# Interaction tower on one core: leftover field pairs as six 64-wide blocks in three half-columns, second-half field stages two at a time, and a new order table

## What was changed

The six pairs among four neighbouring fields a, b, c, d fill three blocks of 128 x 256 rather than four: one block of 64 x 128 weights and four blocks of 64 x 64 weights. The second slot of a left item is used in its first half only, and VectorE and the selector matmul take only that half. No zero padding of weights is left, so two memsets go, and the single weights are loaded to other places, eight of them from the queue of SyncE. In the second half of the batch one F step transposes two stages into one slot, and one ScalarE copy of 128 x 512 takes it out. The table ORDER is new as a whole; by its letters 75 reductions are on ScalarE, 39 on VectorE, 14 on GpSimd, where they were 76, 37 and 15. The rest of the table is cut from the diff here.

```diff
--- before.py
+++ after.py
@@ -32,20 +32,20 @@
 
 
 ORDER = """
...
 """
 
 
@@ -126,10 +126,11 @@
     for s in ITEMS:
         if s[0] == "left":
             m, (q, r) = s[1], at[s]
-            for odd in range(2):
-                runs.append([pair(2 * m - 2 + odd, 2 * m), 2, 0, 32 * (q + odd) + r, 1 - odd])
-                runs.append([pair(2 * m - 2 + 2 * odd, 2 * m - 1 + 2 * odd), 1, 0, 32 * (q + odd) + r + 1 - odd, odd])
-                empty.append((q + odd, r + odd))
+            a, b, c, d = range(2 * m - 2, 2 * m + 2)
+            runs.append([pair(b, c), 2, 0, 32 * q + r, 1])
+            runs += [[pair(i, j), 1, 0, 32 * (q + z) + r + e, 0]
+                     for i, j, z, e in ((a, d, 0, 0), (a, b, 0, 1), (a, c, 1, 0), (c, d, 1, 1))]
+            empty += [(q + 1, r), (q + 1, r + 1)]
     for i, (g, first) in columns_of_rows().items():
         row, left = pair(i, 4 * g), FIELDS - 4 * g
         while left:
@@ -236,7 +237,8 @@
 
     def loads_of(r):
 
-        return sum(max(RANGES[r], 2 * (i // 2 + 1)) < RANGES[r + 1] for i in range(FIELDS - 2))
+        mixed = sum(max(RANGES[r], 2 * (i // 2 + 1)) < RANGES[r + 1] for i in range(FIELDS - 2))
+        return mixed + (RANGES[r + 1] - RANGES[r]) // 4
 
     def range_of(m):
         return max(r for r in range(len(RANGES) - 1) if RANGES[r] <= 2 * m)
@@ -336,9 +338,12 @@
         def _(sp):
             sp.dma_start(ids_sb[:], ids.rearrange("(t p) f -> p t f", p=P)).then_inc(ids_loaded, 16)
             for r in range(len(RANGES) - 1):
-                for i in range(FIELDS - 2):
+                for i in range(FIELDS):
                     j = max(RANGES[r], 2 * (i // 2 + 1))
                     k = RANGES[r + 1] - j
+                    if i % 4 == 2 and RANGES[r] <= i < RANGES[r + 1]:
+                        sp.dma_start(single_weights[0:64, i // 4, 1, :], w[pair(i, i + 1), :, :]
+                                     ).then_inc(weights_loaded[r], 16)
                     if k > 0:
                         sp.dma_start(weights[64 * (i % 2):64 * (i % 2) + 64, place(i, j):place(i, j) + k, :],
                                      w[pair(i, j):pair(i, j) + k, :, :].rearrange("p k l -> k p l")
@@ -392,11 +397,10 @@
         @block.scalar
         def _(act):
             act.dma_start(dense_raw[:], dense_ctx.rearrange("(t p) d -> p t d", p=P)).then_inc(dense_loaded, 16)
-            act.wait_ge(singles_cleared, 3)
+            act.wait_ge(singles_cleared, 1)
             for m in range(MS):
-                i = 2 * m
-                to = single_raw if m % 2 else single_weights
-                act.dma_start(to[0:64, m // 2, 1, :], w[pair(i, i + 1), :, :]).then_inc(singles_loaded, 16)
+                i, to = 4 * (m // 2), single_raw[0:64, m // 2, 1, :] if m % 2 else single_weights[0:64, m // 2, 0, :]
+                act.dma_start(to, w[pair(i, i + 3 if m % 2 else i + 1), :, :]).then_inc(singles_loaded, 16)
             act.dma_start(b1_sb[:], b_top1.rearrange("(t p) -> p t", p=P),
                           allow_slow_non_contiguous=True).then_inc(small_loaded, 16)
             act.dma_start(b2_sb[:], b_top2.rearrange("(t p) -> p t", p=P),
@@ -412,8 +416,10 @@
                 if s[0] == "fields":
                     h, m = s[1:]
                     wait_filled(act, s)
-                    nc.scalar.activation(e_pairs[:, m, HALF * h:HALF * h + HALF], slot(s)[:, 0:HALF], ACT.Copy
-                                         ).then_inc(fields_ready, 1)
+                    nc.scalar.activation(
+                        e_pairs[:, m:m + 1 + h, HALF * h:HALF * h + HALF],
+                        slot(s)[:, 0:HALF * (1 + h)].rearrange("p (m b) -> p m b", b=HALF), ACT.Copy
+                    ).then_inc(fields_ready, 1 + h)
                 elif s[0] == "reduce" and REDUCERS[s[1]] == "act":
                     u = s[1]
                     wait_product(act, *of_unit(u))
@@ -457,8 +463,6 @@
             nc.vector.memset(selector[:], 0.0).then_inc(constants_ready, 1)
             nc.vector.memset(zeros[:], 0.0).then_inc(constants_ready, 1)
             nc.vector.memset(identity[:], 0.0).then_inc(constants_ready, 1)
-            nc.vector.memset(single_weights[0:64, :, 0, :], 0.0).then_inc(singles_cleared, 1)
-            nc.vector.memset(single_weights[64:128, :, 1, :], 0.0).then_inc(singles_cleared, 1)
             nc.vector.memset(single_raw[0:64, :, 0, :], 0.0).then_inc(singles_cleared, 1)
             dve.wait_ge(constants_ready, 3)
             nc.vector.memset(selector[0:64, 31:32], 1.0).then_inc(constants_ready, 1)
@@ -487,10 +491,13 @@
                     else:
                         for odd in range(2):
                             wait_filled(dve, s, odd)
+
+                            c = 1 if what == "left" and odd else 2
                             nc.vector.tensor_tensor(
-                                to[:, 2 * odd:2 * odd + 2, :], slot(s, odd).rearrange("p (c b) -> p c b", c=2),
+                                to[:, 2 * odd:2 * odd + c, :],
+                                slot(s, odd).rearrange("p (c b) -> p c b", c=2)[:, 0:c, :],
                                 of[:, m - 1:m + 1, :] if what == "left" and not odd else
-                                of[:, m:m + 1, :].broadcast_to((P, 2, HALF)), ALU.mult).then_inc(products_ready, 1)
+                                of[:, m:m + 1, :].broadcast_to((P, c, HALF)), ALU.mult).then_inc(products_ready, 1)
                 elif s[0] == "duo":
                     h, g = s[1], DUOS[s[2]][0]
 
@@ -558,7 +565,7 @@
                 if before == "singles":
                     pe.wait_ge(singles_turned, 1)
                 elif before[0] == "fields":
-                    pe.wait_ge(fields_ready, MS * before[1] + before[2] + 1)
+                    pe.wait_ge(fields_ready, MS * before[1] + before[2] + 1 + before[1])
                 elif before[0] == "dense_1":
                     wait_h1(*before[1:])
                 elif before[0] == "dense_2":
@@ -575,6 +582,11 @@
                 return nc.tensor.matmul(slot(s, odd)[:, HALF * c:HALF * c + HALF],
                                         weights_of.rearrange("k p l -> k (p l)"), fields, start=True, stop=True)
 
+            def tile(s, odd, j, weights_of, fields):
+
+                return nc.tensor.matmul(slot(s, odd)[64 * j:64 * j + 64, 0:HALF], weights_of, fields,
+                                        start=True, stop=True)
+
             def pair_weights(i, j):
                 half = 64 * (i % 2)
                 return weights[half:half + 64, place(i, j):place(i, j) + 2, :]
@@ -589,13 +601,15 @@
             for s in STEPS:
                 if s[0] == "fields":
                     h, m = s[1:]
-                    x = MS * h + m
                     free_slot(slot_at[s])
-                    for t in range(TILES):
-                        pe.wait_ge(fields_gathered[x % GATHER_RING][t], 16 * 2 * (x // GATHER_RING + 1))
-                        last = nc.tensor.transpose(
-                            slot(s)[:, P * t:P * t + P],
-                            gathered[:, t, x % GATHER_RING, :, :].rearrange("p f k -> p (f k)"), identity[:])
+                    for stage in range(1 + h):
+                        x = MS * h + m + stage
+                        for t in range(TILES):
+                            at = HALF * stage + P * t
+                            pe.wait_ge(fields_gathered[x % GATHER_RING][t], 16 * 2 * (x // GATHER_RING + 1))
+                            last = nc.tensor.transpose(
+                                slot(s)[:, at:at + P],
+                                gathered[:, t, x % GATHER_RING, :, :].rearrange("p f k -> p (f k)"), identity[:])
                     last.then_inc(slot_filled, 1)
                 elif s[0] == "item" and ITEMS[s[2]][0] == "quad":
                     h, (_, m, v) = s[1], ITEMS[s[2]]
@@ -615,15 +629,16 @@
                     pe.wait_ge(weights_loaded[range_of(m)], 16 * loads_of(range_of(m)))
                     pe.wait_ge(singles_turned, 1)
                     pe.wait_ge(fields_ready, x + 1)
-                    of = e_pairs[:, m - 1, HALF * h:HALF * h + HALF]
+                    first, second = (e_pairs[:, k, HALF * h:HALF * h + HALF] for k in (m - 1, m))
+                    a, b, c = 2 * m - 2, 2 * m - 1, 2 * m
                     for odd in range(2):
                         free_slot(slot_at[s, odd])
-                    for odd in range(2):
-                        block(s, odd, 1 - odd, pair_weights(2 * m - 2 + odd, 2 * m), of[64 * odd:64 * odd + 64, :])
-                    second = e_pairs[64:128, m, HALF * h:HALF * h + HALF]
-                    for odd, single in enumerate((of[0:64, :], second)):
-                        block(s, odd, odd, single_weights[64 * odd:64 * odd + 64, g, :, :], single
-                              ).then_inc(slot_filled, 1)
+
+                    tile(s, 0, 1, single_weights[0:64, g, 0, :], first[0:64, :])
```

(27 more changed lines are left out.)

## What the kernel has to compute

```python
e = stack([tbl_f[ids[:, f]] for f in range(32)], axis=1)      # [512, 32, 64]
# for the 496 pairs i < j of the 32 fields:
z[b, p] = sum_kl e[b, i, k] * w[p, k, l] * e[b, j, l]         # w: [496, 64, 64]
h = concatenate([z, dense_ctx], axis=1)                       # [512, 496 + 16]
h = maximum(h @ W_top1 + b_top1, 0)                           # [512, 512]
h = maximum(h @ W_top2 + b_top2, 0)                           # [512, 256]
y = h @ W_top3                                                # [512, 1]
```

## The kernel as it stood

| | |
|---|---|
| median of 3 runs (us) | 226.64 (226.25 to 226.88) |
| profiled execution (us) | 226.67, span 224.8 |
| TensorE matmul busy (us) | 201.5 (90%) |
| VectorE busy (us) | 175.4 (78%) |
| ScalarE busy (us) | 164.6 (73%) |
| GpSimd busy (us) | 153.9 (68%) |
| chain that ended last | PE 83%, POOL 8%, issue 3%, DMA 3% |

### One profiled run, no edit

One profiled execution on the slowest core, in us unless ns is written; L12 is line 12 of the kernel. 1 busy time (PEld: TensorE's weight loads), 2 busy tenths in 40 slices (PEclk: granted clock), 3 DMA queues, 4 the chain that ended last, 5 costly groups with the idle time before them and its releaser, 6 DMA issues.

```text
span 224.8 us, 5447 instructions
## 1 busy us (share of the span) xinstructions
PE 201.5 (90%) x1504; PEld 131.9 (59%) x1504; DVE 175.4 (78%) x214; ACT 164.6 (73%) x1265; POOL 153.9 (68%) x223
## 2 busy tenths in 40 slices
PE   0007799999999999999999999999999999999996
PEld 0005455465676666666666667676785777765583
DVE  7000246759999999999999999999998999999210
ACT  0022100029999999999999999999999989999311
POOL 4777777777777777777777777777773886867000
DMA  3899999997321331111111111111100000000000
GB/s 66 170 198 197 206 177 210 201 206 178 71 61 40 82 71 31 29 28 29 23 35 26 29 25 32 23 31 26 29 7 4 0 6 0 0 1 3 3 0 0
DMA packets 40921, 14.36 MB, mean 64 GB/s; under 512 B 37819, under 2 KB 38331, under 8 KB 40892
## 3 DMA queue, kind: packets, MB, share of 16 engines
q1 hardware_dynamic: 33916, 9.51, 22.8%
q0 software_dynamic: 4096, 4.20, 9.6%
q10 hardware_dynamic: 2880, 0.30, 1.2%
HBM read 14.00 MB, written 0.00 MB: 62 GB/s over the span
## 4 chain that ended last, share of the span: by engine, by line
PE 83%; POOL 8%; issue 3%; DMA 3%; DVE 1%; ACT 0%; DVEq 0%
PE slots L575 27%; PE slots L636 27%; PE z_ps L664 13%; POOL gathered L369 8%; PE slots L596 5%; PE slots L688 3%; PE slots L703 3%; PE slots L694 3%; DMA gathered<-in_tbl,ids_sb 2%; DMA ids_sb<-in_ids 1%; PE slots L711 1%; DVE rows L507 1%; DVE products L484 1%; PE slots L677 1%; PE z_ps L654 0%
## 5 line engine op out<-in xcount | busy, mean ns | idle before, releaser
L369 POOL DMA_INDIRECT gathered<-in_tbl,ids_sb x128 | 121.1, 946 | 40.1 <-issue 36.3
L423 ACT ACTIVATE rows<-rows 128x64 f32<-128x64 f32 x608 | 145.5, 246 | 2.7 <-DVE rows L507 2.6
L423 ACT ACTIVATION_READ_ACCUMULATOR rows<-rows 128x1 f32 x608 | 116.8, 192 | 0.0
L507 DVE TENSOR_TENSOR rows<-slots,gathered 128x1024 f32<-128x1024 f32 x60 | 70.8, 1213 | 4.3 <-PE slots L636 4.1
L636 PE MATMUL slots<-weights,e_pairs 64*128 64x256 f32 x512 | 65.9, 388 | 0.5 <-DVE rows L507 0.2
L575 PE MATMUL slots<-e_pairs,weights 64*128 64x256 f32 x448 | 64.7, 412 | 0.6 <-ACT e_pairs L415 0.6
L484 DVE TENSOR_TENSOR products<-slots,e_pairs 128x1024 f32<-128x1024 f32 x47 | 56.5, 1214 | 9.4 <-PE slots L575 9.4
L636 PEld LDWEIGHTS slots<-weights,e_pairs 64*128 64x128 f32 x512 | 48.0, 186 | 14.2 <-issue 10.4
L575 PEld LDWEIGHTS slots<-e_pairs,weights 64*128 64x128 f32 x448 | 42.4, 196 | 20.1 <-issue 16.4
L490 DVE TENSOR_TENSOR products<-slots,e_pairs 128x512 f32<-128x512 f32 x34 | 21.8, 681 | 20.3 <-PE slots L575 20.2
L384 POOL TENSOR_TENSOR rows<-rows 128x256 f32<-128x256 f32 (+4 forms) x75 | 29.7, 396 | 11.1 <-DVE rows L507 6.4
(11 more groups left out here) (39 smaller groups left out, 71.2 us busy)
## 6 DMA issues: line engine op xcount, KB each, us to landing
weights<-in_L_rec_w SPq DMA_DIRECT2D x48, 128.0 KB
gathered<-in_tbl,ids_sb POOLq DMA_INDIRECT x128, 2.5
weights<-in_L_rec_w SPq DMA_DIRECT2D x10, 64.0 KB
weights<-in_L_rec_w SPq DMA_DIRECT2D x6, 96.0 KB
w_sb<-in_W_top SPq DMA_DIRECT2D x1, 512.0 KB
w_sb<-in_W_top SPq DMA_DIRECT2D x32, 2.0 KB
w_sb<-in_W_top SPq DMA_DIRECT2D x24, 4.0 KB
weights<-in_L_rec_w SPq DMA_DIRECT2D x10, 32.0 KB, 2.1
```

The lines of the kernel that those rows point to most:

```text
L369: pool.indirect_dma_start(out=gathered[:, t, x % GATHER_RING, f, :], out_offset=None, in_=tables[2 * m + f], in_offset=bass.IndirectOffset ...
L423: last = nc.scalar.activation(of, of, ACT.Copy, accum_out=row_sums_of(u)[:, t, k:k + 1])
L507: nc.vector.tensor_tensor(to, both_slots(s).rearrange("p o (t k) -> p o t k", t=TILES), fields.unsqueeze(1).broadcast_to((P, 2, TILES, 4 * ...
```

## Forecast, written ahead of the run

TensorE was taken to bound the kernel from about 30 us on. Fused F steps (1.6 to 3.2 us) and fewer slot waits (0.5 to 1), less some for the table, gave 226.6 - 2.6 = 224.0 us, range 220.5 to 227.3.

## Timing with the edit

New time over old: 1.041, so slower.

The kernel after takes 236.2 us (median of six, 234.77 to 239.21), the kernel before 226.68; the ratio is 1.041 (95% interval 1.036 to 1.047). It is 9.5 us slower. The ratio leaves out the slowest of the six, 239.21 us, more than 1.5% above the fastest. The profiled execution of the kernel after is its fastest, 234.77 us with a span of 232.6 us, against a span of 224.8 us before.

A forecast was written before the change was run, and what follows sets the result against it.

The forecast's parts named there:

- the turn count of a left item: Left items on TensorE: two turns as before, about 1.0 us, if small blocks on different quarters overlap.
- The other side: Left items: 64 x 64 blocks overlap with nothing, up to four turns, 16 x 0.25 to 0.5 us, about 228.5 us; slower 0.17.
- VectorE and ScalarE: VectorE saves 2.9 us net, ScalarE has fewer, wider copies; TensorE waits less for slots, 0.5 to 1 us.
- the shorter selector matmul frees nothing: Selector matmul of the left items on TensorE: it runs beside three full ones, so shortening it saves nothing.
- The fused F steps: F steps, second half of the batch: eight change-overs fewer at 0.2 to 0.4 us each, 1.6 to 3.2 us off TensorE.
- The table: New table ORDER: it may fit worse and take some of the gain; no size of its own given.
- The first weights: Start of the kernel: first weights land about a microsecond earlier, which the gathers swallow.

## Review

### Why the prediction was wrong

The prediction was 224.0 us, in a range of 220.5 to 227.3, and faster with a chance of 0.70. Measured were 236.2 us, 9.5 us slower than before.

**The main cause.** The new left items mix a 64 x 128 block with 64 x 64 blocks, and TensorE ran blocks of different shape one after the other even where they use different rows. A left item takes three turns (a turn is the time of blocks that run side by side) in place of two, 1.78 us in place of 0.97 in the two items compared; over all 16 the timelines give 29.9 us against 18.1. The new left items alone, put into the kernel before, took 237.7 us, 11.4 more; the kernel after with its left items put back took 226.1 us; with all six blocks 64 x 64 it took 225.5 us.

**The step that failed** was the turn count of a left item. The prediction put the first two small blocks in one turn, "the 64 x 128 block with the other two the next, so again two turns, about 1.0 us, if small blocks on different quarters overlap". The condition named is met: with six small blocks, twelve instructions took 1.01 us. What does not overlap is the large block with the small ones. Its turn, 0.62 us, stands alone. A change of order showed that the rows are not the reason: with the large block last, directly behind a small one on the other row half, it still began only when that was through, and such an item took three turns, 1.63 us. In eight of the 16 items of the same kernel the next step is a 64 x 128 block on the rows of that small one, and the large block started together with it (at 115.26 and 115.27 us). The 0.15 us between 1.78 and 1.63 go with one change of shape fewer. The Trainium skill has the rule in TensorEngine Tiling (Array Packing), Key Properties: changing the tiling mode, not just the tile, drains the engine, while tiles of one mode run independently. The traces agree with both halves: the large block took 0.62 us alone, and twelve instructions of small blocks took 1.01 us.

**The other side** was seen and priced too low. It named 64 x 64 blocks that overlap neither with each other nor with the large one, at 0.25 to 0.5 us an item and 228.5 us; 16 times that on top of 224.0 us is 228 to 232 us, so 228.5 is the low end even by its own terms. Right was only the large one's part, and that alone was 0.81 us in the items compared: a whole further turn and the pauses at the changes of shape.

**VectorE and ScalarE.** VectorE's busy time fell from 175.4 to 173.1 us, 2.3 where 2.9 were forecast; the operation of 256 columns took 0.416 us. That the shorter selector matmul frees nothing was right: eight selector matmuls (16 instructions) take 1.85 us on TensorE before and after. With TensorE's busy time up by 8.8 us, from 201.5 to 210.3, the relief elsewhere had nothing to give; both engines stood idle for longer.

**The fused F steps**, forecast at 1.6 to 3.2 us by fewer change-overs on TensorE, were about right in size and wrong in mechanism. Past the start-up one stage took TensorE 0.37 us and two fused 0.59, so 0.15 us a step, below the 0.2 to 0.4 of the forecast. The forecast had read a transpose at 15.4 / 64 = 0.24 us, a mean over the slow start too; 0.37 us a stage are 0.19 us each, since a transpose is one instruction in these traces and not two. Taking the fused steps apart in the kernel after cost 2.4 us past the start-up in the one execution profiled, 2.3 of them in waits of TensorE for slots and copies.

**The table.** Past the start-up, the new table and the fused steps with old left items are 2.0 us faster than the kernel before (181.9 against 183.9 us), inside the 1.6 to 3.2 us forecast for the fused steps. The start-up, up to the end of the third left item, takes 1.5 us more (42.4 against 40.9 us): TensorE waits 4.4 us for gathers there, before 1.7. The prediction had given the table nothing to lose at the start. How much of the 1.5 us is the order and how much the clock was not separated. So even with two turns an item the gain was small: the kernel with six small blocks, at 225.52 us against 226.35, is inside the predicted range but gains 0.8 us where 2.6 were forecast. The first weights did come 1.8 us earlier (in the kernel after, TensorE's first wait ends at 16.1, not 17.9 us), and the gathers did swallow that: the first left item begins at 20.8 us, before at 20.6.

**The size of the loss.** The profiled execution of the kernel after has a span 7.8 us longer than that of the kernel before: 1.2 us up to the end of the third left item, 6.6 behind it. Behind it the new left items cost 8.6 us in the kernel after (190.5 against 181.9 with the old ones put back) and 8.9 us in the kernel before (192.8 against 183.9), and the rest of the change gives back 2.0. In a second profiled execution of the kernel after the part up to the third left item was 4.7 us longer than before, the 3.5 between the two being the clock, so the span was 10.8 us longer. By the timelines the 13 left items behind the start-up are 9.8 us dearer than those of the kernel before (23.1 against 13.3). That the kernels differ by 0.9 us less would fit VectorE's shorter work, which was not shown.

### What to carry to other kernels

When an engine is full, count turns and not area. For the shapes measured here, fp32 blocks of 64 x 64 and 64 x 128, blocks run side by side in TensorE only with blocks of the same shape, and one more change of shape inside a left item went with 0.15 us more. Three blocks' worth of work in mixed shapes (1.78 us) was slower than four in one shape with zero padding (0.97 us); cut everything to the smaller shape (1.01 us) or leave the padding. And when a kernel begins by waiting for loads, compare traces from a point behind the start-up before putting a difference of a few microseconds down to an edit.

### What the runs showed of the hardware

**Four 64 x 64 fp32 blocks in one turn.** On four different quarters they take the time of one: in the kernel with six small blocks four of them (eight instructions) were through in about 0.48 us, as long as three of them took in the kernel with the large block last.

**TensorE's clock at the start moves by itself.** Two executions of the same kernel after had spans of 232.6 and 235.6 us. In the first TensorE ran at its full rate from about 30 us on. In the second it reached that at about 30 us too, waited 1.1 us, worked on at full rate to about 33.4 us and fell back to a granted clock of 0.50 (1.2 GHz) until about 40.2 us; a stretch of 5 us held 30 instructions in place of 44. A wait of 1.12 us for a slot had ended at 31.5 us; the first execution has one of 0.64 us for a gather in that place. What made the clock fall is not shown. It costs 3.5 us up to the third left item.

It does not explain this kernel's whole spread from 234.8 to 239.2 us. The two slowest executions, 238.81 and 239.21 us, have a mean granted clock of 1.00, so they had no such fall in that column, and neither was profiled. A later rise would fit. The profiled execution of the kernel with one stage per F step reached the full rate only at about 41 us, though its steps up to there are those of the kernel after.

The column does not show the slow stretch before the rise. The same work of 16 instructions, in the first execution before the rise and behind it:

```profile
26.31 3.79 PE L582 MATMUL slots<-e_pairs,weights 64*128 64x256 f32 x16
38.39 2.00 PE L582 MATMUL slots<-e_pairs,weights 64*128 64x256 f32 x16
```

The granted clock reads 1.00 around both, so the durations tell more than that column. The Trainium skill, TensorE: Matmul & The Clock Gate, Part 1, has two levels of 1.2 and 2.4 GHz and calls the rise variable from run to run, by about half a microsecond. The traces agree with the levels, but the rise came at about 30 us in one kernel and at about 41 us in another with the same work up to there.
